# Half of the output projection moved into the attention loop, and dummy transposes taken out

**Profiler page.** How to read it: one execution, slowest core, us unless ns; L and a number is a source line. 1 busy time by engine, 2 the same in 40 slices (tenths; PEclk the granted TensorE clock), 3 DMA queues, 4 the chain that set the end, 5 groups by cost and what they waited for, 6 DMA issues and landing times.

```text
span 3592.7 us, 39228 instructions; the slowest of 8 cores (3583.2 to 3592.7 us)
## 1 busy us (share of the span) xinstructions
PE 3313.7 (92%) x15568; PEld 1563.4 (44%) x15568; DVE 754.6 (21%) x1526; ACT 386.8 (11%) x709; POOL 398.4 (11%) x365
## 2 busy tenths in 40 slices
PE   3677975599999999999999999999999999999998
PEld 2553323344444444444444444444444444444443
DVE  2433543311020110201202112021120211201102
ACT  3321422301000000000000000000000000000000
POOL 0000100001101111011110110101101011011110
PEclk9568986599999999999999999999999999999999
DMA  4133641037868667677675766757758577676764
GB/s 155 36 44 39 65 53 24 1 47 71 93 90 79 64 84 69 79 80 75 82 73 72 83 66 85 77 71 82 71 78 81 68 80 67 91 71 75 82 61 126
DMA packets 678657, 259.68 MB, mean 72 GB/s; under 512 B 596688, under 2 KB 674896, under 8 KB 675408
## 3 DMA queue, kind: packets, MB, share of 16 engines
q0 software_dynamic: 674448, 231.83, 58.3%
q1 hardware_dynamic: 2880, 16.98, 1.3%
q10 hardware_dynamic: 1152, 8.39, 0.7%
HBM read 480.58 MB, written 8.39 MB: 136 GB/s over the span
## 4 chain that ended last, share of the span: by engine, by line
PE 90%; DVE 3%; ACT 2%; issue 2%; DMA 1%; ACTq 1%; DVEq 0%; SPq 0%; POOLq 0%
PE ps L835 25%; PE ps L887 25%; PE ps L849 25%; PE ps L443 4%; PE ps L735 3%; PE ps L470 2%; PE ps L519 2%; PE ps L354 1%; PE ps L671 1%; PE ps L391 0%; DVE STAT L300 0%; PE pt L698 0%; PE ps L674 0%; ACT A L687 0%; PE ps L651 0%
## 5 line engine op out<-in xcount | busy, mean ns | idle before, releaser
L835 PE MATMUL ps<-XN,WA 128*128 128x512 bf16 x4224 | 957.1, 380 | 1.6 <-DMA WA<-wg 1.6
L849 PE MATMUL ps<-XN,WA 128*128 128x512 bf16 x4224 | 954.8, 379 | 0.0
L887 PE MATMUL ps<-U,A 128*128 128x512 bf16 x4224 | 913.6, 379 | 11.3 <-DVE A L864 11.3
L887 PEld LDWEIGHTS ps<-U,A 128*128 128x128 bf16 x4224 | 412.4, 98 | 512.5 <-issue 16.9
L835 PEld LDWEIGHTS ps<-XN,WA 128*128 128x128 bf16 x4224 | 413.8, 98 | 501.5 <-issue 4.7
L849 PEld LDWEIGHTS ps<-XN,WA 128*128 128x128 bf16 x4224 | 413.3, 98 | 498.4
L864 DVE TENSOR_TENSOR A<-GS,ps 128x512 bf16<-128x512 f32 x264 | 181.4, 687 | 1645.9 <-PE ps L849 1645.9
L860 ACT ACTIVATE GS<-ps 128x512 f32<-128x512 f32 x264 | 157.7, 597 | 2505.9 <-PE ps L835 2505.9
L905 DVE SCALAR_TENSOR_TENSOR OA<-ps,CMB,OA 128x512 f32<-128x512 f32 x256 | 180.4, 746 | 442.0 <-PE ps L887 442.0
L277 POOL DMA_DIRECT2D WA<-wg x88 | 100.5, 1142 | 855.2 <-PE ps L835 818.6
L443 PE MATMUL ps<-XN,WA 128*128 128x512 bf16 x640 | 148.3, 388 | 1.0 <-DMA WA<-wqT 1.0
(11 more groups left out here) (117 smaller groups left out, 1180.7 us busy)
## 6 DMA issues: line engine op xcount, KB each, us to landing
WA<-wg POOLq DMA_DIRECT2D x88, 512.0 KB, 6.8
WA<-wu POOLq DMA_DIRECT2D x88, 512.0 KB, 6.3
U<-wd POOLq DMA_DIRECT2D x32, 1408.0 KB, 10.6
WA<-swg POOLq DMA_DIRECT2D x44, 512.0 KB, 7.0
WA<-swu POOLq DMA_DIRECT2D x44, 512.0 KB, 6.6
U<-swd POOLq DMA_DIRECT2D x16, 1408.0 KB, 10.6
WA<-x_prefix ACTq DMA_DIRECT2D x8, 1024.0 KB, 5.0
OA<-x_main SPq DMA_DIRECT2D x8, 1024.0 KB, 20.2
```

Of the source, the lines that this page charges most:

```text
L835: ins = e.matmul(PS[bg][:, :], WA[:, gbase + ic * 128: gbase + (ic + 1) * 128], XN[:, ic * NT + tt * 512: ic * NT + tt * 512 + 512], start ...
L849: ins = e.matmul(PS[bu][:, :], WA[:, ubase + ic * 128: ubase + (ic + 1) * 128], XN[:, ic * NT + tt * 512: ic * NT + tt * 512 + 512], start ...
L887: ins = e.matmul(PS[pair[kk]][:, :], A1[:, i * NT + ct * 128: i * NT + ct * 128 + 128], UB[:, dbase + i * 512: dbase + (i + 1) * 512], sta ...
```

**Starting point.**

| what | before |
|---|---|
| time, median of 3 runs | 3596.66 us |
| the profiled execution's own time | 3594.21 us |
| its span, slowest core | 3592.7 us |
| TensorE busy, share of the span | 92% |
| granted TensorE clock, 100 to 150 us (normalization) | 0.57 |
| granted TensorE clock, 575 to 700 us (attention loop) | 0.50 |
| TensorE busy, 640 to 660 us | 10.15 us of 20 |
| granted TensorE clock, 720 to 730 us (output projection) | 1.00 |
| TensorE's waits for the scaled eviction, attention loop | 33.9 us in 24 waits |

**Computes.**

```python
xn = _layernorm(x)
# attention: q, k, v from xn, rotary embedding, then
qf = elu(q) + 1.0
kf = elu(k) + 1.0
...
state = state + k_s[..., :, None] * v_s[..., None, :]   # for each token
z = z + k_s
num = einsum('bhe,bhed->bhd', q_s, state)
den = einsum('bhe,bhe->bh', q_s, z)[..., None] + EPS
out = num / den
...
attn = out @ Wo.T
# feed-forward: shared = silu(xn @ sw_gate) * (xn @ sw_up) @ sw_down, 8 experts of 1408 in the same form
x = x + attn + routed + sigmoid(xn @ shared_gate_w) * shared
```

**Modification.** The dummy transposes after each chunk's statistics go. The first two weight slices of the output projection are loaded ahead of the attention loop. After every odd chunk the four groups of passes 0 and 1 for that chunk and the one before are put on a list; after each block of four heads one group is taken off it, as 16 matmuls into bank 5 and an addition on VectorE. What is left on the list after the loop runs at its end, and only passes 2 and 3 stay where they were.

```diff
-    def ham_keep(dep_ops, n=2):
-        p.add("tensor", lambda e, n=n: [e.transpose(PS[6][:, 128:256], ID32[:, :], ID32[:, :])
-                                        for _ in range(n)][-1],
-              deps=dep_ops, tag="hamk")
...
             ln_statsB("p_%d" % (pc - 1), pc - 1)
-            ham_keep([p.ops[-1]])
             ln_statsB("m_%d" % (pc - 1), 8 + pc - 1)
-            ham_keep([p.ops[-1]])
...
+    def wo_slice_load(fq):
+        if fq % 2 == 0:
+            sl_t, sl_bufs = UB, u_bufs(0, 16384)
+        else:
+            sl_t, sl_bufs = WA, wa_bufs(0, 8192)
+        for qq in range(4):
...
+            dma("gpsimd", dst, src, writes=sl_bufs, tag="wo%d_%d" % (fq, qq))
+        wo_sl[fq] = (sl_t, sl_bufs)
+
+    def wo_group(fq, ct, bank=5):
+        sl_t, sl_bufs = wo_sl[fq]
+
+        def mm(e, ct=ct, sl_t=sl_t, bank=bank):
+            ins = None
+            for cc in range(16):
+                ins = e.matmul(PS[bank][:, :],
+                               A1[:, cc * NT + ct * 128: cc * NT + ct * 128 + 128],
+                               sl_t[:, cc * 512:(cc + 1) * 512],
+                               start=(cc == 0), stop=(cc == 15))
+            return ins
+        p.add("tensor", mm, reads=sl_bufs + [b_a1[cc2] for cc2 in range(16)],
+              writes=[b_ps[bank]], tag="womm%d_%d" % (fq, ct))
+        p.add("vector", lambda e, ct=ct, fq=fq, bank=bank: e.tensor_tensor(
+            OA[:, ct * DM + fq * 512: ct * DM + (fq + 1) * 512],
+            OA[:, ct * DM + fq * 512: ct * DM + (fq + 1) * 512],
+            PS[bank][:, :], ALU.add),
+            reads=[b_ps[bank], b_oa[ct]], writes=[b_oa[ct]],
+            tag="woev%d_%d" % (fq, ct))
+
+    wo_slice_load(0)
+    wo_slice_load(1)
+    wo_pend = []
 
     for c in range(TCH):
...
                     reads=[b_ps[nbank], b_denr], writes=[b_a1[h]], tag="oev%d_%d" % (c, h))
+            if wo_pend:
+                wo_group(*wo_pend.pop(0))
         state_ktok("m", c)
...
+        if c % 2 == 1:
+            for wfq in (0, 1):
+                for wct in (c - 1, c):
+                    wo_pend.append((wfq, wct))
+
+    while wo_pend:
+        wo_group(*wo_pend.pop(0))
 
-    for fq in range(4):
+    for fq in (2, 3):
         if fq % 2 == 0:
             sl_t, sl_bufs = UB, u_bufs(0, 16384)
```

More of the change, by code:

```diff
@@ L640, in build_program @@
         dma("sync", dbg["vt"].ap()[:, :], VT[:, :], reads=[b_vt], tag="dbgvt")
+    wo_sl = {}
+    def wo_slice_load(fq):
[4 more added lines that the diff above has]
+        for qq in range(4):
+            dst = sl_t[:, qq * 2048:(qq + 1) * 2048].rearrange("p (c f) -> p c f", f=512)
+            src = d_woT[qq * 512:(qq + 1) * 512, fq * 512:(fq + 1) * 512].rearrange(
+                "(c p) f -> p c f", p=128)
+            dma("gpsimd", dst, src, writes=sl_bufs, tag="wo%d_%d" % (fq, qq))
[21 more added lines that the diff above has]
+    wo_pend = []
     for c in range(TCH):
```

**Forecast.** A wait in the attention loop, not work, was taken to bound it. Twelve groups 56, slow first groups 8, tail 18, late slice 18, less 56 taken out, gave +44 us: 3640 us, range 3612 to 3668.

**Outcome.** The edit cost 1.6% of the run time.

The changed kernel takes 3651.99 us (median) against 3595.39 us before: 1.0157 times as long, with a 95% interval of 1.0145 to 1.0169, some 57 us more.

What follows compares the result with a forecast made beforehand.

Steps and rivals of the forecast that it cites:

- The waits around a group: Attention loop: each group waits for the fourth scaling and delays the next mask on VectorE, 1.2 us a group.
- The half clock: Attention loop: the first group of each chunk starts at half clock, about 8 us more.
- The tail: After the attention loop: four groups on a single bank cost 4 x 4.5 = 18 us.
- The third weight slice: Before pass 2: TensorE stands 15 us for the late load, then restarts at half clock for 2.5 us more.
- The dummy transposes: After each chunk's statistics: taking them out gives nothing, as the normalization behind them waits for the same statistics.
- The faster outcome named in the prediction: Attention loop: groups keep the clock up and run wholly inside the 1.34 us waits, 16 us gained, about 3580 us.

**Why the prediction was right, and which term was too small.**

The main cause of the 57 us is the attention loop. A projection group (16 matmuls of the moved passes) names every head's buffer of A1 there, so it waits for the scaled evictions of the block just computed, in which ScalarE writes four heads' outputs into A1, though it reads none of them; TensorE idles 2.1 us ahead of each of twelve groups, and the clock falls in that wait or shortly after it, so that eleven of the twelve take 5.3 us and more in place of 3.6. With that dependence narrowed to the columns that a group reads, and nothing else changed, the kernel took 3605.9 to 3606.9 us against 3652: 45 of the 57 us were gone.

- **Direction and time.** 3640 us in 3612 to 3668 was forecast, 3652 measured: slower, and for the reasons given. That the total came so close is in part luck: for the loop, waits and slow clock were forecast some 20 us too low, and 8.5 us of that was made up by a gain that was not forecast (both below).
- **The waits around a group.** The prediction said that a group would wait for all four scaled evictions and hide little. It did: 2.0 to 2.2 us of idle time before each. It put the added waits at 1.2 us a group, 14 us: 0.6 for that later start and 0.6 for the next block's masked product, which waits on VectorE behind the group's addition. On core 7, whose figures these are, TensorE's idle time in the loop rose from 153.75 - 75.26 = 78.5 us to 230.58 - 133.03 = 97.6 us, by 19.1 us. Waits for the scalings rose by 25.3 + 21.1 - 33.9 = 12.5 us, more than 12 x 0.6, because the groups behind a chunk's last block wait where TensorE had not waited before; waits for the masked product rose by 8.3 us, about as forecast.
- **A gain that was not forecast.** TensorE's other work in the loop took 133.03 - 66.26 (the twelve groups) = 66.8 us in place of 75.3: behind a group the attention's matmuls ran at full clock, 0.22 us in place of 0.32 for one. So the loop's 76.8 us are 43.3 for the groups at full clock, 22.9 for the slow clock (below) and 19.1 of idle time, less 8.5.
- **The half clock: the step that failed.** The prediction charged 8 us, for the first group of each of three chunks. The twelve groups took 66.26 us by the trace, and twelve at full clock take 12 x 3.61 = 43.32 us, so the slow clock cost 22.9 us: eleven groups of twelve, not three, ran in part at 0.50. The trace of the kernel before showed the loop at 0.50 throughout; the prediction took it that one dense group would lift the clock for the chunk. That lift does not outlast the idle wait ahead of the next group: with the wait filled by eight unused matmuls, nine of twelve groups took 3.61 us. The Trainium skill, "TensorE: Matmul & The Clock Gate", section "HAM oscillation — how this bites in real kernels", describes a loop whose bursts of matmuls are parted by waits and which therefore starts every burst at the low clock. This trace agrees in part: of the nine groups that follow another one in their chunk, three began at a granted clock of 0.50, five began at 1.00 and fell to 0.50 within 1.3 us, and one kept 1.00.
- **The tail**, the four groups left on the list after the loop. 18 us forecast, 21.2 measured. Its groups cost 4.55 us each by the single PSUM bank that they share, as forecast; the first began late by 1.25 us and took 6.28 us, in part at the low clock.
- **The third weight slice**, which can load only after the tail's second group. 15 us of wait and 2.5 us of slow clock forecast; 17.0 us and 30.73 - 27.79 = 2.9 us measured. With the slice loaded ahead of the loop the kernel took 3631.8 us, 20 us less.
- **The dummy transposes.** Nothing forecast, and nothing visible: the loop's first matmul came at 548.1 to 554.4 us on the eight cores before and at 551.4 to 554.3 us after. No run put them back alone.
- **The faster outcome named in the prediction** needed groups at full clock that run inside the waits. The narrowed dependence brought the clock, but hardly the hiding: a group added 2.6 us to the loop for 3.47 us of work, yet the loop's idle time was only 6.7 us under that of the kernel before; the rest was attention work at full clock. The kernel was still 12 us slower than before, with the late slice and the tail left in it. No run joined the narrowed dependence with the early load.

**What to carry to other kernels.**

Before dense work is put into another stage's waits, follow what it has to wait for there: a dependence tracked more coarsely than the data makes filler work wait for the very thing it should cover. Price it at the clock that the host stage has, and look again whether the idle time that is left between the pieces takes the clock down each time. A shorter time for the filler is not yet hiding: compare the stage's idle time before and after. When a pass leaves a stage, ask which transfers it was covering.

**What was not expected of the hardware.**

The clock fell after waits of only 2.1 us, and in five of nine groups the wait itself showed no sign of it: ahead of the group at 733.49 us on core 7 the clock was still 1.00 in the last microsecond of the idle time (732.5 to 733.5 us) and 0.50 from 734.5 to 737.5 us, when TensorE was busy all the time. A low clock in a dense stretch can thus be the price of the idle time before it. Removing the 2.1 us wait was worth more than 2.1 us: 12 x 2.1 = 25 us of idle time went, and about 19 us of slow matmuls with it. The same wait did not always cost the clock: one group of the nine kept it.
